# Two-layer transformer block: scan loop, first attention to routing, and spreading of combine weights reordered

**Profiler page.** How to read it: one execution, slowest core, us unless ns; L and a number is a source line. 1 busy time by engine, 2 the same in 40 slices (tenths; PEclk the granted TensorE clock), 3 DMA queues, 4 the chain that set the end, 5 groups by cost and what they waited for, 6 DMA issues and landing times.

```text
span 1160.9 us, 18344 instructions
## 1 busy us (share of the span) xinstructions
PE 1077.0 (93%) x5731; PEld 598.5 (52%) x5731; DVE 898.1 (77%) x1786; ACT 751.8 (65%) x1104; POOL 247.9 (21%) x287
## 2 busy tenths in 40 slices
PE   7898778999999898989999999999979999999998
PEld 4333364777777442322222222223336888888886
DVE  6998875565555756999999999987547888887775
ACT  4857266888878424456666767787746666666664
POOL 0000011889989243411000110011120000000000
PEclk9998989999999998999999999999988999999999
DMA  6000013999995513310000000000001311011001
GB/s 182 1 0 1 0 51 77 218 212 200 196 200 111 130 40 64 72 59 2 2 2 1 1 2 2 1 2 1 2 1 62 105 64 61 25 42 63 0 1 37
DMA packets 40206, 66.58 MB, mean 57 GB/s; under 512 B 14778, under 2 KB 31322, under 8 KB 34778
## 3 DMA queue, kind: packets, MB, share of 16 engines
q1 hardware_dynamic: 40130, 65.56, 23.8%
HBM read 62.30 MB, written 3.11 MB: 56 GB/s over the span
## 4 chain that ended last, share of the span: by engine, by line
PE 63%; DVE 22%; ACT 7%; issue 5%; POOL 1%; DMA 1%; SPq 0%; DVEq 0%; POOLq 0%; ACTq 0%
PE ps L1044 11%; PE ps L1045 10%; PE ps L1046 10%; PE ps L1271 9%; DVE arena_b L2143 8%; PE ps L1207 7%; PE ps L1254 3%; PE ps L838 2%; DVE arena_b L1878 2%; PE ps L1220 2%; DVE arena_b L2068 1%; POOL parts L777 1%; DVE arena_b L2150 1%; PE ps L875 1%; ACT arena_b L1639 1%
## 5 line engine op out<-in xcount | busy, mean ns | idle before, releaser
L1639 ACT ACTIVATE arena_b<-ps 128x1024 f32<-128x1024 f32 (+3 forms) x320 | 272.8, 894 | 136.3 <-PE ps L1254 134.8
L1044 PE MATMUL ps<-parts 128*128 128x512 f32 x640 | 252.4, 394 | 10.2 <-POOL parts L777 7.8
L1046 PE MATMUL ps<-parts 128*128 128x512 f32 x640 | 249.3, 390 | 0.0
L1045 PE MATMUL ps<-parts 128*128 128x512 f32 x640 | 249.2, 389 | 0.0
L2143 DVE TENSOR_REDUCE arena_b<-ps 128x1 f32<-128x512 f32 x384 | 237.9, 683 | 7.0 <-PE ps L1207 5.8
L1207 PE MATMUL ps<-arena_a 48*128 48x128 bf16 (+5 forms) x832 | 185.0, 310 | 18.2 <-DVE arena_b L2143 9.7
L777 POOL TENSOR_TENSOR parts<-arena_b,parts 128x512 fp32r<-128x512 f32 x128 | 166.8, 1312 | 64.0 <-ACT parts L1572 59.3
L1207 PEld LDWEIGHTS ps<-arena_a 48*128 48x128 bf16 (+1 forms) x832 | 60.2, 94 | 204.9 <-DVE arena_b L2143 132.1
L1271 PE MATMUL ps<-arena_b 128*32 128x512 f32 (+3 forms) x1280 | 151.9, 547 | 1.2 <-POOL arena_b L821 0.6
L2068 DVE SCALAR_TENSOR_TENSOR arena_b<-ps,arena_a 128x512 f32<-128x512 f32 x128 | 87.0, 689 | 78.1 <-PE ps L1046 78.1
L1044 PEld LDWEIGHTS ps<-parts 128*128 128x128 f32 x640 | 120.1, 188 | 47.5 <-POOL parts L777 19.2
(11 more groups left out here) (300 smaller groups left out, 1121.4 us busy)
## 6 DMA issues: line engine op xcount, KB each, us to landing
arena_a<-root_weights SPq DMA_DIRECT2D x60, 512.0 KB, 6.7
arena_b<-expert_weights SPq DMA_DIRECT2D x7, 1024.0 KB, 6.8
arena_a<-q_parts SPq DMA_DIRECT2D x36, 64.0 KB
wslot<-in_L_ffn_up_w SPq DMA_DIRECT2D x8, 256.0 KB, 6.9
wslot<-in_L_ffn_down_w SPq DMA_DIRECT2D x8, 256.0 KB, 7.4
wslot<-in_L_ffn_w_gate SPq DMA_DIRECT2D x8, 256.0 KB, 2.8
wslot<-in_L_ffn_w_up SPq DMA_DIRECT2D x8, 256.0 KB, 3.1
wslot<-in_L_ffn_w_down SPq DMA_DIRECT2D x8, 256.0 KB, 4.1
```

The source lines that it names most:

```text
L1044: mm(bank, w(0), x(0), start=start, stop=False)
L1045: mm(bank, w(0), x(1), start=False, stop=False)
L1046: return mm(bank, w(1), x(0), start=False, stop=stop)
L1639: a(probs[:, s % 2, 2 * pair:2 * pair + 2, off:CW], ps[:, 2 + 2 * pair:4 + 2 * pair, off:CW], ACT.Exp, scale=scale).then_inc(p2_exp, 1)
```

**Old kernel.**

| what | value |
|---|---|
| median of 3 runs | 1166.73 us (1164.99 to 1166.74) |
| profiled execution, its time | 1162.68 us |
| its span | 1160.9 us |
| TensorE busy | 1077.0 us (93%) |
| VectorE busy | 898.1 us (77%) |
| ScalarE busy | 751.8 us (65%) |
| GpSimd busy | 247.9 us (21%) |
| granted clock, mean | 0.98 of full speed |

**Task.**

```python
h = layernorm(x) * (1 + ca) + sa
z = causal_conv(h @ W_in) + b_conv              # values, gates, scores
p_w = exp(clip(scale * s_raw, -20, 20)) * time_w
phi = x_val[..., None] * theta
poly = w[0] + w[1] * x5 - w[2] * x5 ** 2
num_re, num_im, den = cumsum([p_w * poly * cos(phi), p_w * poly * sin(phi), p_w])
re, im = num_re / max(den, 1e-4), num_im / max(den, 1e-4)
rsq = rsqrt(mean(re ** 2 + im ** 2) + 1e-5)     # over the entries of one head
y = (re * rsq * ns_re) @ W_re + (im * rsq * ns_im) @ W_im
x = x + ga * ((y * silu(gate)) @ W_out)         # first residual
h = layernorm(x) * (1 + cb) + sb
scores = sigmoid(h @ router_w.T)                # 64 experts
# 4 of 8 groups by their two best, then 8 experts, weights scaled to 2.5
routed = sum over e of combine[:, e] * (relu(h @ up[e]) ** 2 @ down[e])
x = x + gb * (routed + relu(h @ shared_up) ** 2 @ shared_down)
# layer 1: causal attention of 16 heads, then 8 dense experts with a gate
```

**Modification.** In the scan loop TensorE projects the values of chunk c+2 ahead of the gates of chunk c+1, and in the last chunk sums the first half of the squares ahead of the last two mixing products. ScalarE computes the sines of chunk c+2 at the end of a turn, after the root, and loads its function tables by hand. VectorE computes the floor under the mean square in a function of its own and takes the last residuals, statistics, variances and scalings in another order. The generic `norm(1)` is replaced by functions of its own on all three engines: its transposes go to four banks, and of the two copies of each transposed chunk the one to `hs0` moves off its old place. The splitting of the expert weights and of the stream (`low0`, `low_h`) moves behind the routing. `NPE` falls from 2 to 1, so the combine weights of pair 1 are loaded by DMA. On GpSimd the filling of `vaug` moves behind the routing.

```diff
@@ -33,7 +33,7 @@
 NLOAD = NPAIR // GP
 NSH = ISH // P
 NCBUF = 4
-NPE = 2
+NPE = 1
 LOOK = 3
 NBUF = LOOK + 1
 
@@ -750,11 +750,6 @@
             nc.gpsimd.memset(hT[:, 0:PAD], 0.0).then_inc(pad_zero, 1)
 
 
-            pool.wait_ge(x1_ready, NC)
-            nc.gpsimd.memset(vaug, 0.0).then_inc(vzero, 1)
-            pool.wait_ge(vzero, 1)
-            nc.gpsimd.memset(vaug[:, :, :, HD:HD + 1], 1.0).then_inc(vzero, 1)
-
             pool.wait_ge(ld_c, 16 * 12)
             g = nc.gpsimd
             swap = wqb[:, 1, :].rearrange("p (n two) -> p n two", two=2)
@@ -769,6 +764,11 @@
             g.tensor_copy(wk1[:, :, 0], kv[:, :, 1, 0]).then_inc(wk_ready, 1)
             g.tensor_copy(wk1[:, :, 1], kv[:, :, 0, 0]).then_inc(wk_ready, 1)
             g.tensor_copy(wv, kv[:, :, :, 1]).then_inc(wk_ready, 1)
+
+            pool.wait_ge(comb_ready, 1)
+            nc.gpsimd.memset(vaug, 0.0).then_inc(vzero, 1)
+            pool.wait_ge(vzero, 1)
+            nc.gpsimd.memset(vaug[:, :, :, HD:HD + 1], 1.0).then_inc(vzero, 1)
 
             def low_unit(n0, k):
 
@@ -923,16 +923,30 @@
                     pe.wait_ge(bd_ready, 1)
                 if c >= 2:
                     pe.wait_ge(yg_ready, c - 1)
-                for n in range(2 * M0):
-                    pe.wait_ge(num_ready, 2 * M0 * c + n + 1)
-                    last = mm(ps[:, 6 + c % 2, :], bd[:, n // M0, n % M0].rearrange("p k j -> p (k j)"),
-                              nums[:, c % 2, n, :], start=(n == 0), stop=(n == 2 * M0 - 1))
-                last.then_inc(y_mm, 1)
-                for n in range(2 * M0):
-                    if n % M0 == 0:
-                        pe.wait_ge(sq_ready, 2 * c + n // M0 + 1)
-                    last = mm(ps[:, c % 2, :], blk[:, :], sqs[:, n, :], start=(n == 0), stop=(n == 2 * M0 - 1))
-                last.then_inc(ss_mm, 1)
+
+                def mixed(some):
+
+                    for n in some:
+                        pe.wait_ge(num_ready, 2 * M0 * c + n + 1)
+                        last = mm(ps[:, 6 + c % 2, :], bd[:, n // M0, n % M0].rearrange("p k j -> p (k j)"),
+                                  nums[:, c % 2, n, :], start=(n == 0), stop=(n == 2 * M0 - 1))
+                    if some[-1] == 2 * M0 - 1:
+                        last.then_inc(y_mm, 1)
+
+                def summed(i):
+
+                    pe.wait_ge(sq_ready, 2 * c + i + 1)
+                    for n in range(M0 * i, M0 * i + M0):
+                        last = mm(ps[:, c % 2, :], blk[:, :], sqs[:, n, :], start=(n == 0), stop=(n == 2 * M0 - 1))
+                    if i == 1:
+                        last.then_inc(ss_mm, 1)
+
+                cut = 2 * M0 if c < NC - 1 else 2 * M0 - 2
+                mixed(range(cut))
+                summed(0)
+                if cut < 2 * M0:
+                    mixed(range(cut, 2 * M0))
+                summed(1)
 
             def out0(c):
 
@@ -953,10 +967,12 @@
             for c in range(NC):
                 if c == 1:
                     pe.wait_ge(rw_ready, 2)
-                if c + 1 < NC:
-                    gates0(c + 1)
+                if c == 0:
+                    gates0(1)
                 if c + 2 < NC:
                     values0(c + 2)
+                if 1 <= c < NC - 1:
+                    gates0(c + 1)
                 if c == 0:
                     scores0(3)
                     pe.wait_ge(rw_ready, 1)
@@ -964,6 +980,7 @@
                     out0(c - 2)
                 mix(c)
             out0(NC - 2)
+            spare(12, 4, ident)
             out0(NC - 1)
 
 
@@ -974,16 +991,22 @@
                               hT[:, PAD + t * P:PAD + (t + 1) * P], rwT[:, :], start=True, stop=True)
                 last.then_inc(lg_mm, 1)
 
-            def between0(c):
-
-                if c:
-                    route0(c - 1)
-                else:
-                    spare(6, 7, ident)
-
-            spare(20, 7, ident)
-            norm(1, between0)
-            route0(NC - 1)
+            def turn1(c):
+
+                pe.wait_ge(ln_xn, NC + c + 1)
+                for k, t in enumerate(tiles(c)):
+                    last = nc.tensor.transpose(ps[:, c, k * P:(k + 1) * P], xn[:, t, :], ident[:, :])
+                last.then_inc(ln_tr, 1)
+
+            turn1(0)
+            spare(6, 6, ident)
+            turn1(1)
+            route0(0)
+            turn1(2)
+            route0(1)
+            turn1(3)
+            route0(2)
+            route0(3)
 
             def rhs(c):
                 return hT[:, PAD + c * CW:PAD + (c + 1) * CW]
@@ -1466,7 +1489,6 @@
 
             def root(c):
                 act.wait_ge(q_ready, c + 1)
-                nc.scalar.preload_act_table_set("natural_log_exp_and_others")
                 step(a(ssq, ssq, ACT.Ln, scale=2.0 ** -16))
                 settle()
                 a(fac[:, 0, :], ssq, ACT.Exp, scale=-0.5).then_inc(rt_ready, 1)
@@ -1519,20 +1541,49 @@
                 if c + 2 < NC:
                     values(c + 2)
                     rounds(c + 2)
-                if 1 <= c < NC - 1:
-                    trig(c + 1)
                 squares(c, 0)
                 if c == 0:
                     for k in range(1, NC):
                         decays(k)
+                elif c + 1 < NC:
+                    gates(c + 1)
                 squares(c, 1)
+                if 1 <= c < NC - 1:
+                    nc.scalar.preload_act_table_set("natural_log_exp_and_others")
                 if c >= 1:
                     root(c - 1)
                 if c + 2 < NC:
-                    gates(c + 2)
+                    nc.scalar.preload_act_table_set("silu_and_others")
+                    trig(c + 2)
             root(NC - 1)
 
-            norm(1)
+            def deviations1(c):
+
+                act.wait_ge(ln_var, NC + c + 1)
+                a(sd[:, TPC * c:TPC * c + TPC], mv[:, TPC * c:TPC * c + TPC, 1], ACT.Sqrt).then_inc(ln_sd, 1)
+
+            def spread1(c):
+
+                act.wait_ge(ln_tr, NC + c + 1)
+                a(hT[:, PAD + c * CW:PAD + (c + 1) * CW], ps[:, c, :], ACT.Identity,
+                  bias=modc[:, 0, 2:3], scale=modc[:, 0, 3:4]).then_inc(ln_h, 1)
+
+            def high_h0(c):
+
+                act.wait_ge(ln_h, NC + c + 1)
+                a(hs0[:, 0, chunk(c)], hT[:, PAD + c * CW:PAD + (c + 1) * CW], ACT.Copy)
+
+            deviations1(0)
+            deviations1(1)
+            deviations1(2)
+            spread1(0)
+            deviations1(3)
+            nc.scalar.preload_act_table_set("sigmoid_and_others")
+            spread1(1)
+            high_h0(0)
+            spread1(2)
+            high_h0(1)
+            spread1(3)
 
 
             def high0(slot, n, loaded):
@@ -1541,8 +1592,6 @@
                     act.wait_ge(ld_w0[slot], loaded)
                 a(wsp0[:, slot, 0, piece(n)], wslot[:, slot, piece(n)], ACT.Copy).then_inc(w0_hi, 1)
 
-            high0(0, 0, 32)
-            high0(0, 1, None)
             act.wait_ge(lg_mm, NC)
             a(scores.rearrange("p (b n) e -> p b (n e)", b=2), ps[:, 4:6, :], ACT.Sigmoid).then_inc(sig_ready, 1)
             for n in range(NSH * NC):
@@ -1558,6 +1607,10 @@
             act.wait_ge(wm_mm, 1)
             a(wq.rearrange("p a d -> p (a d)"), ps[:, 2, 0:2 * D], ACT.Copy).then_inc(wm_ready, 1)
             a(wkv.rearrange("p a d -> p (a d)"), ps[:, 3, 0:3 * G1 * HD], ACT.Copy).then_inc(wm_ready, 1)
+            high_h0(2)
+            high_h0(3)
+            high0(0, 0, 32)
+            high0(0, 1, None)
             for c in range(NC):
                 act.wait_ge(comb_tr, c + 1)
                 a(scT[0:E0, chunk(c)], ps[0:E0, c, :], ACT.Sqrt).then_inc(comb_T, 1)
@@ -1880,12 +1933,17 @@
                     if c == 0 and n in (1, 3):
                         decay_scores(2 + n // 2)
 
+            def floor(c):
+
+                to = tmp[:, 1 + c % 2, :]
+                chain(v.tensor_scalar(to, den[:, chunk(c)], 1e-4, None, ALU.max))
+                chain(v.scalar_tensor_tensor(to, to, EPS, to, ALU.mult, ALU.mult))
+
             def mean_square(c):
 
-                chain(v.tensor_scalar(tmp[:, 1, :], den[:, chunk(c)], 1e-4, None, ALU.max))
-                chain(v.scalar_tensor_tensor(tmp[:, 1, :], tmp[:, 1, :], EPS, tmp[:, 1, :], ALU.mult, ALU.mult))
                 dve.wait_ge(ss_mm, c + 1)
-                v.scalar_tensor_tensor(ssq, ps[:, c % 2, :], 1.0 / (2 * H0 * M0), tmp[:, 1, :], ALU.mult, ALU.add)\
+                v.scalar_tensor_tensor(ssq, ps[:, c % 2, :], 1.0 / (2 * H0 * M0), tmp[:, 1 + c % 2, :],
+                                       ALU.mult, ALU.add)\
                     .then_inc(q_ready, 1)
 
             def gated(c):
@@ -1947,9 +2005,29 @@
                 for t in tiles(c):
                     step(v.bn_stats(stats[:, t, :], xt[:, t, :]))
 
+            def variances1(c):
+
+                settle()
+                for t in tiles(c):
+                    step(v.bn_aggr(mv[:, t, :], stats[:, t, :]))
```

(54 more changed lines are left out.)

**Effect.** Faster: a run takes 1.2% less time than it did.

The kernel after takes 1151.24 us (median of 4 runs, 1148.70 to 1157.13); the kernel before, in 4 runs, 1165.86 us. The ratio is 0.9875 with a 95% interval of 0.9843 to 0.9908, so about 14.6 us less, between 10.7 and 18.3.

A forecast was written before the change was run, and what follows sets the result against it. The prediction took no single engine as the limit, but three successive stretches that each shorten or lengthen the path. Its terms, 3.1 + 9.7 + 3.5 - 3 = 13.3 us less, gave 1153.4 us, range 1148 to 1160.

The forecast's parts named there:

- The wait ahead of the first gating vanishes: Scan loop: VectorE's 3.15 us wait for ScalarE's root before the gating of chunk 0 vanishes, about 3.1 us less.
- The second wait vanishes as well: Scan loop: VectorE's 2.81 us wait before the gating of chunk 2 vanishes too, counted inside the 9.7 us term.
- The tail, 9.7 us less: From last gating to VectorE's first routing step, 19.8 us before: gating 3.1 us earlier, 13.2 us left behind it, 9.7 less.
- The spreading, 3.5 us less: Spreading combine weights after routing: two pairs take 7.01 us, one pair half, 3.5 us less.
- The new wait for pair 1's DMA, 3 us: Start of expert loop: pair 1 now comes by DMA, store 4.2 us and each load 8.8 us; new wait 3 us.
- The way to a slower kernel, pair after pair late: Expert loop: little spare DMA queue, each pair 0.5 us late over 32 pairs, 16 us, ending at 1169.4 us; slower 0.03.
- the sum of 13.3 us: Whole kernel: the forecast's total saving, 3.1 + 9.7 + 3.5 - 3 = 13.3 us less, giving 1153.4 us.

**Why the prediction was right, and which of its steps were not.**

The forecast was 1153.4 us (1148 to 1160), faster with 0.94; measured were 1151.24 us, 1.25% less. The main cause is that the path to the expert routing became shorter: in the traces the routing begins at 152.27 instead of 166.83 us, 14.56 us earlier, and the whole execution ends 13.9 us earlier. The part of the scan loop alone, put on the kernel before, brought the last gating (VectorE's multiplication of chunk 3 with root and gate) 5.9 us forward and the time to 1157.69 us. Against that kernel, the full change begins its routing another 6.9 us earlier (159.14 to 152.27 us), which is the new tail, the work between that gating and the routing; about 1 us of the 6.9 hangs on TensorE's clock. The rest of the 14.56, 1.8 us, goes with a stretch of low clock that the profiled execution before met in its tail. Spreading the combine weights of one pair of experts instead of two is worth 1.0 us in the traces.

- **The wait ahead of the first gating vanishes, 3.1 us: right in size (3.3 us), wrong in half its reason.** The forecast named two causes, TensorE's values projected ahead of the gates, and the sines no longer ahead of ScalarE's root. With TensorE's order alone put back, the values came 4.0 us later, the root ended at 90.98 us, and VectorE, which came to the gating at 93.08 us, did not wait. With the rest of the change in place ScalarE's new order is enough, and TensorE's isn't needed. That step failed.
- **The second wait vanishes as well: right.** It had two parts. With the scan loop changed alone, the waits ahead of the gatings of chunks 2 and 3 fell from 2.81 to 1.39 and from 2.64 to 1.36 us, about a table load of 1.28 us each. The loads written ahead of each root ran though the table was already there: between the two loads at 134.34 and 144.41 us ScalarE loaded no other. The Trainium skill ("ScalarE: Activation LUTs", section "What ACT_TABLE_LOAD costs") gives 1283 ns for a load and 2.66 us with the drain for a switch of sets; the trace agrees with the first figure, and the waits fell by that alone. For the drain the measurement decides: at a true switch of sets, at 93.25 us in the kernel before, ScalarE's next instruction began 0.01 us behind the end of the load. The rest of the two waits went with VectorE's new order, which puts other work there: with that order alone put back they were 1.39 and 1.36 us again.
- **The tail, 9.7 us less: right in size, but for the clock.** The forecast had the last gating 3.1 us earlier by its own part and 13.2 us left behind it. The traces give 3.91 us and 12.46 us; behind the gating that is 7.34 us less than the 19.8 us of the kernel before, and 11.25 less in all. The forecast took the 19.8 us for a property of the kernel; with the same old tail and TensorE at full clock it measured 18.03 us, so 1.77 us go with the low clock of the execution before. TensorE stood idle for 7.19 us ahead of that stretch, and for 1.07 us at the same product in the kernel after; so the old order may have brought the low clock about, and whether these 1.77 us are the change's or chance stays open. About 1 us of the 3.91 is the clock's too: in another execution with the same order up to the routing, twelve mixing products on TensorE took 8.21 instead of 7.08 us, and the last gating came 1.00 us later. Of the new tail's parts, VectorE's order (statistics and variances of three chunks ahead of the last gating) is the larger: put back alone it cost 4.94 us in the traces, or 3.9 against that other execution, and the kernel took 1156.16 us. ScalarE's order (one copy of two on the way, splitting and table load out of the way) cost 2.91 us when put back alone. What TensorE's part of the tail is worth alone isn't shown.
- **The spreading, 3.5 us less: right,** 3.43 us.
- **The new wait for pair 1's DMA, 3 us: right in kind, 2.4 us in size.** The store took 4.21 us, and pair 1's two loads had both landed 7.1 us after the first was issued; the forecast had priced store and load at 13 us in all, with a load at the 8.8 us of a loaded queue, and then taken something off for an empty one. With two pairs spread the wait ended with TensorE again and not with a DMA, and from the loop's first to its fifth product, the first with pair 1, passed 5.13 instead of 7.54 us.
- **The way to a slower kernel, pair after pair late: it didn't happen.** Behind the fifth product no wait of VectorE in the expert loop ends with a DMA; the distance to the kernel before is 13.90 us at that product, 13.95 at the loop's last and 13.9 at the end.
- **Missing from the sum: TensorE's clock.** The same 18 filler matmuls ahead of the transposes of the combine weights took 5.75 us after and 4.06 before, because a stretch of granted clock 0.72 fell on them, and 1.69 us of the gain went there. That the sum of 13.3 us came so close to the traces' 13.9 is in part luck: the clock took 1.69 us in this place, and gave 1.77 in the tail (by chance or by the change) and about 1 ahead of the last gating, and the sum had none of it. Between the medians the distance is 14.6 us, with an interval of 10.7 to 18.3.

**What to carry to other kernels.**

When one engine sets the pace and waits for a short chain on another, look at what that other engine does ahead of the chain: with 5.8 us of sines moved behind the root, a wait of 3.15 us went away, with none of that work saved. At the seam between two stages, do for the early chunks all that can be done before the last chunk arrives, and leave on the path only what needs that last chunk. A transfer that is taken off an engine and given to the DMA queue has to be priced from its first use: here 3.43 us became 1.0 in the traces.

**What the runs showed of the hardware that was not expected.**

- A table load that is written by hand runs again even where its set is already loaded: 1.28 us at 144.41 us in the kernel before, 10 us behind the same load and with none between.
- The granted clock of TensorE fell to its lower level (1.2 GHz, half of full speed) for another length of time, or not at all, at the same place of the program. Ahead of the 18 fillers TensorE was busy 2.51 of 4.00 us in the kernel after and 2.50 of 4.00 in the kernel before; the fillers then ran at 0.72 for the first and at 1.00 for the second, 5.75 and 4.06 us. Ahead of the mixing products of chunk 3 it stood idle for 4.12 us both in the kernel after and in the run with 8 fillers for 18, which are alike up to there; the clock from 120 to 130 us was 0.83 and 0.67, and twelve products took 7.08 and 8.21 us. So two traces can differ by 1 to 2 us in stretches that the edit doesn't touch, and a difference of that size has to be looked for in TensorE's rows before it is put down to an edit.
- Filler matmuls, which do no work of the kernel, can come to stand on its path when the clock is low. In the kernel before the granted clock was 0.50 from 147 to 152.5 us, behind 7.19 us in which TensorE was idle; the 20 fillers that began in that stretch took 5.70 us, and the transposes behind them began at 155.91 us, though their input was ready at 154.79. With the scan loop alone changed, the same fillers took 4.63 us at full clock.
